# Weighing the last keys' values in 64-row by 32-column tiles, with the sums ahead of the values

### Which function is being tuned?

```python
def _L0_xattn_ref(x, context, Wq, bq, Wk, bk, Wv, bv, Wo, bo):    # L1 alike, with a causal mask
    ...
    scores = jnp.einsum('bhtd,bhcd->bhtc', q, k) / jnp.sqrt(jnp.asarray(d, x.dtype))
    attn = jax.nn.softmax(scores, axis=-1)
    out = jnp.einsum('bhtc,bhcd->bhtd', attn, v)
    out = out.transpose(0, 2, 1, 3).reshape(B, T, D)
    return out @ Wo.T + bo
...
x = x + _L0_xattn_ref(_layernorm(x, axis=-1), ctx_1024, ...)   # 16 heads of 16, 154 keys
x = x + _L0_ffn_ref(_layernorm(x, axis=-1), ...)               # top 2 of 9 experts, silu
x = x + _L1_xattn_ref(_layernorm(x, axis=-1), ctx_1024, ctx_1024, ...)
x = x + _L1_ffn_ref(_layernorm(x, axis=-1), ...)               # first 1024 tokens' pairs, 8 experts, gelu
return x
```

### Which lines change?

The tail matmuls (`vt`, `ont`) read and use 64 rows instead of 128, the ones that aren't zero: array tiles of 64 rows by 32 columns, eight of them, those of `a` = 0 in rows 0 to 63 and those of `a` = 1 in rows 64 to 127. `weigh`'s second argument is now the kind of output: `weigh(u, 0)` makes the sums of all eight pairs, `weigh(u, 1)` the values. Each call issues the eight tail matmuls first (`start=True`), then the main ones. Both signals `pv_mm` now come from `weigh(u, 1)`, and both banks must be free before `weigh(u, 0)`. ScalarE's list has `m_out` and `q_high(n, 0)` ahead of the sums, and DVE's has both `q_bias` and the maxima 4 and 5 ahead of `normalise(p, 0)`, maximum 6 ahead of `normalise(p, 1)`.

```diff
--- before.py
+++ after.py
@@ -784,26 +784,30 @@
                             i = t.matmul(dst, identr, maskM if m < NS else maskT, start=False, stop=True)
                     i.then_inc(s["st_mm"], 1)
 
-                def weigh(u, a):
+                def weigh(u, half):
+
 
 
                     U, b = NU * L + u, u // UB
-                    if a == 0:
+                    if half == 0:
                         pe.wait_ge(s["exped"], ME * (U + 1))
                         pe.wait_ge(s["v_cp"], 4 * (L * NB + b + 1))
-                    if U > 0:
-                        pe.wait_ge(s["oT_in"], 2 * U - 1 + a)
-                    for half in range(2):
-                        for k in range(HP + 1):
+                        if U > 0:
+                            pe.wait_ge(s["oT_in"], 2 * U)
+                    cols = (slice(UN, 2 * UN), slice(0, UN))[half]
+                    for a in range(2):
+                        at = slice(2 * a * TC, 2 * (a + 1) * TC)
+                        for g in range(4):
+                            t.matmul(bO[a][g * TC:(g + 1) * TC, cols], (ont[at, a], vt[at, b, 4 * a + g])[half],
+                                     probs[at, NS + g // 2, g % 2 * UN:(g % 2 + 1) * UN], start=True, stop=False)
+                    for a in range(2):
+                        for k in range(HP):
                             for g in range(4):
                                 j = 4 * a + g
-                                if k < HP:
-                                    w, rows = (vX[:, b, j, k], onm[:, k])[half], probs[:, j, k * UN:(k + 1) * UN]
-                                else:
-                                    w, rows = (vt[:, b, j], ont[:, a])[half], probs[:, NS + g // 2, g % 2 * UN:(g % 2 + 1) * UN]
-                                m = t.matmul(bO[a][g * TC:(g + 1) * TC, half * UN:(half + 1) * UN], w, rows,
-                                             start=k == 0, stop=k == HP)
-                    m.then_inc(s["pv_mm"], 1)
+                                m = t.matmul(bO[a][g * TC:(g + 1) * TC, cols], (onm[:, k], vX[:, b, j, k])[half],
+                                             probs[:, j, k * UN:(k + 1) * UN], start=False, stop=k == HP - 1)
+                        if half == 1:
+                            m.then_inc(s["pv_mm"], 1)
 
                 def output(u, x):
                     U, T = NU * L + u, NT * L + UT * u + x
@@ -1141,10 +1145,10 @@
                     on(n, xnT_out)
                     on(f, rstd1_of)
                     on(f, scale1)
+                    on(e, m_out)
+                    on(n, q_high, 0)
                     on(p, sums_ln, 0)
                     on(p, sums_out, 0)
-                    on(e, m_out)
-                    on(n, q_high, 0)
                     on(p, sums_ln, 1)
                     on(p, sums_out, 1)
                     on(r, x2T_out)
@@ -1544,13 +1548,13 @@
                     on(f, aggr1)
                     on(f, shift1)
                     on(a, peak, 3)
+                    on(n, q_bias, 0)
+                    on(a, peak, 4)
+                    on(a, peak, 5)
+                    on(n, q_bias, 1)
                     on(p, normalise, 0)
-                    on(a, peak, 4)
-                    on(n, q_bias, 0)
-                    on(a, peak, 5)
+                    on(a, peak, 6)
                     on(p, normalise, 1)
-                    on(n, q_bias, 1)
-                    on(a, peak, 6)
                     on(a, peak, 7)
                     on(a, high, 0)
                     on(r, gate)
```

### What did one profiled run look like?

One profiled execution on the slowest core, in us unless ns is written; L12 is line 12 of the kernel. 1 busy time (PEld: TensorE's weight loads), 2 busy tenths in 40 slices (PEclk: granted clock), 3 DMA queues, 4 the chain that ended last, 5 costly groups with the idle time before them and its releaser, 6 DMA issues. The chain is left out here.

```text
span 1001.4 us, 18861 instructions
## 1 busy us (share of the span) xinstructions
PE 869.9 (87%) x6606; PEld 729.2 (73%) x6607; DVE 350.2 (35%) x1013; ACT 366.3 (37%) x748; POOL 235.4 (24%) x298
## 2 busy tenths in 40 slices
PE   6689999973999999999999872898888849999996
PEld 3367777652988899999999641676565629999995
DVE  5266676533311121222122153875755300000000
ACT  2467777641211112121212124476665612222220
POOL 3121133322033200000000342434424001323322
PEclk9589999995999999999999955599899969999999
DMA  7500001106567666656666121121100075666561
GB/s 250 226 1 1 2 27 38 41 25 226 210 205 206 205 222 233 226 204 217 237 225 242 63 102 63 63 86 43 41 24 23 6 304 165 195 166 202 163 199 22
DMA packets 36590, 135.20 MB, mean 135 GB/s; under 512 B 7984, under 2 KB 21296, under 8 KB 26800
## 3 DMA queue, kind: packets, MB, share of 16 engines
q1 hardware_dynamic: 26208, 115.58, 33.2%
q0 software_dynamic: 10320, 18.79, 7.2%
HBM read 115.45 MB, written 18.90 MB: 134 GB/s over the span
## 5 line engine op out<-in xcount | busy, mean ns | idle before, releaser
L954 PE MATMUL bank<-xtT,arena 128*128 128x128 f32 x2496 | 292.4, 277 | 0.0
L954 PEld LDWEIGHTS bank<-xtT,arena 128*128 128x128 f32 x2496 | 287.4, 194 | 0.1
L963 PE MATMUL bank<-arena,hidT 128*128 (+1 forms) x848 | 193.7, 379 | 1.5 <-DVE xy L1606 0.8
L963 PEld LDWEIGHTS bank<-arena,hidT 128*128 128x128 f32 x848 | 156.3, 190 | 20.9 <-issue 2.3
L745 PE MATMUL bank<-fast 96*128 96x308 f32 x256 | 95.0, 385 | 33.6 <-DVE nmax L1400 32.4
L1400 DVE TENSOR_REDUCE nmax<-bank 128x2 f32<-128x308 f32 x224 | 102.3, 470 | 58.2 <-PE bank L745 57.0
L1062 ACT ACTIVATE arena<-bank 128x512 f32<-128x512 f32 x160 | 90.4, 598 | 12.0 <-PE bank L777 6.7
L745 PEld LDWEIGHTS bank<-fast 96*128 96x128 f32 x256 | 51.0, 204 | 57.5 <-DVE nmax L1400 39.0
L1181 ACT COPY xtT<-bank 128x256 f32<-128x256 f32 x63 | 23.5, 372 | 182.2 <-PE bank L639 182.2
L588 POOL DMA_DIRECT2D ffn<-xy x40 | 22.0, 549 | 285.6 <-DVE xy L1603 285.6
L639 PE MATMUL bank<-ident,arena 128*96 128x128 f32 (+2 forms) x384 | 74.1, 307 | 15.0 <-ACT fast L1046 4.8
(11 more groups left out here) (194 smaller groups left out, 1036.3 us busy)
## 6 DMA issues: line engine op xcount, KB each, us to landing
arena<-in_w SPq DMA_DIRECT2D x40, 1408.0 KB, 6.1
arena<-in_u SPq DMA_DIRECT2D x31, 1024.0 KB, 4.9
xy<-rows SPq DMA_DIRECT2D x63, 128.0 KB, 4.9
arena<-in_w SPq DMA_DIRECT2D x9, 768.0 KB, 10.8
ffn<-xy POOLq DMA_DIRECT2D x40, 128.0 KB, 3.8
rows<-xtT SPq DMA_DIRECT2D x17, 128.0 KB, 4.7
pack<-in_pack SPq DMA_DIRECT2D x2, 1024.0 KB, 7.1
out<-X SPq DMA_DIRECT2D x2, 1024.0 KB, 10.9
```

Of the source, the lines that this page charges most:

```text
L954: m = t.matmul(dst, w[:, k, n * P:(n + 1) * P], xtT[:, u, k, :], start=k == 0, stop=k == KC - 1)
L963: m = t.matmul(mY[:, 0:D], hidT[:, u, c * P:(c + 1) * P], arena[:, bass.ds(e * SW[L] + c * D, D)], start=c == 0, stop=c == nk - 1)
```

### How long did it take before?

| | |
|---|---|
| median of 3 runs | 1002.73 us (1002.66 to 1002.74) |
| profiled execution, its own time | 1002.89 us |
| its span | 1001.4 us |
| PE busy | 869.9 us (87%) |
| PEld busy | 729.2 us (73%) |
| DVE busy | 350.2 us (35%) |
| ACT busy | 366.3 us (37%) |
| POOL busy | 235.4 us (24%) |

### What happened to the run time?

Change in run time: -0.64%.

| | before | after |
|---|---|---|
| median | 1002.74 us (1002.66 to 1005.7, 5 runs) | 997.0 us (995.5 to 998.15, 5 runs) |
| ratio, with 95% interval | | 0.9936 [0.9919, 0.9953] |
| span of the profiled execution | 1001.4 us | 995.5 us |

The change is faster by 5.7 us, 0.6%. Timed once more on another chip, whose runs of the kernel before went from 1001.85 to 1008.58 us, it took 998.65 us against 1004.78 us, ratio 0.9949 [0.9931, 0.9966].

The account below looks back on a forecast made before the run. The prediction took TensorE to bound the attention stages where the change acts, except some steps of the second. Its terms, 14 - 5 - 1.6 - 2, gave about 5.5 us gained, so 997.2 us, range 990.5 to 1004.

Parts of the forecast that it names:

- two large terms: Per 16 units of both attentions: 14 us saved by eight tiles side by side, 5 us lost to changes of tile shape.
- what is given back: Losses besides the shape changes: 1.6 us for later sums at pipeline ends, perhaps 2 us in steps held by VectorE or gathers.
- exceptions in the second one: Second attention: some steps aren't TensorE's own; from 700 to 724 us it is busy 18.65 us of 24, VectorE 19.61.
- The gross gain: Weighing's tail matmuls: four groups of 0.44 us become two, saving 0.88 us a unit, 14 us over 16 units.
- The fear that eight instructions in 0.44 us might be the limit of issue: Weighing's tail matmuls: 8 instructions in 0.44 us may already be the issue rate, so nothing saved; about 1008 us.
- The price of a change of shape: Weighing on TensorE: 0.1 to 0.2 us each, two more a unit, about 0.3 us a unit, 5 us in all.
- the later sums at the pipeline's ends: ScalarE has two pairs behind the last matmul instead of one: 0.8 us later at each pipeline's end, 1.6 us in all.
- steps held by others: Attention steps held by VectorE or the gathers give back perhaps 2 us more.
- In mid-pipeline the new order mostly hides it: Away from the pipeline ends, the new order mostly hides the 0.8 us by which ScalarE's sums come later.
- The rival: Weighing's tiles don't overlap or are issue-bound; shape changes and later sums cost 5 to 7 us; about 1008 us; slower: chance 0.16.

### Why was the prediction right?

It forecast 997.2 us, and 997.0 was measured. The mechanism and its two large terms were right. That the two times agree to 0.2 us is luck: the kernel after ranged from 995.5 to 998.15 us, and what is given back was right in its total alone, not in its parts.

**What bounds it.** The prediction had TensorE bound the attention, with exceptions in the second one. That held. The first attention, from the first weighing to the last, went from 137.1 to 133.9 us; from 79 to 213 us TensorE was busy 127.3 us of 134, at the full granted clock. In the second, the chain of work from 640 to 700 us consists mostly of gathers, GpSimd, ScalarE and VectorE, and a faster TensorE gives 0.1 us a step there or nothing.

**The main cause** is the eight 64-row tiles side by side. Sixteen fp32 instructions, which took 0.88 us in two groups of four matmuls, take 0.59 us in one group of eight, change of shape included. With the tail matmuls put back to 128 rows and all else as changed, the kernel took 1003.23 us against 998.65 on the same chip. The new engine lists without the new weighing took 1004.47 against 1005.57 of the kernel before, a ratio of 0.9994 [0.9975, 1.0012]: no gain.

**The gross gain**, 0.88 us a unit and 14 us in all, was taken from groups of 0.44 us, on the bare assumption that all eight tiles run at once. They do. The fear that eight instructions in 0.44 us might be the limit of issue was unfounded: sixteen go in about the same time.

**The price of a change of shape** was estimated at 0.1 to 0.2 us, twice a unit, 5 us in all. Measured: 0.15 us in the change, 0.14 us where the old kernel got three more a call. That leaves 14 - 5 = 9 us by the prediction. The calls came out 0.27 us shorter where nothing interrupts them, 32 x 0.27 = 8.6 us. TensorE's busy time fell by 8.6 us too, but two traces of one kernel differ by 2 to 4 us in that sum (861.3 and 863.2 us with the change), so this closer agreement shows little.

**What is given back** was put at 1.6 us for the later sums at the pipeline's ends and 2 us for steps held by others. The total is near, about 3 of 8.6 us, but its parts are others.

- The later sums cost nothing. The prediction had two pairs of ScalarE operations behind the last matmul of a unit. The first bank's signal comes before the call that makes the values is through, so ScalarE makes the first pair beside the second bank's matmuls and only one pair stands behind the last matmul, as before. From the end of the last weighing to the first matmul of `output` it was 2.85 us before and 2.84 after in the first attention, 1.42 and 1.41 in the second. The end of the first attention in the kernel after, from 212.2 us:

```profile
211.96 0.83 PE L807 MATMUL bank<-arena 128*32 128x256 f32 x12
211.99 0.38 ACT L1073 ACTIVATE arena<-bank 128x256 f32<-128x256 f32 x1 [3.27 <-PE bank L807]
...
212.85 0.38 ACT L1073 ACTIVATE arena<-bank 128x256 f32<-128x256 f32 x1
...
215.63 1.10 PE L818 MATMUL bank<-pack,arena 128*128 128x256 f32 x4 [0.36 <-DVE z L1450]
```

- The new order of the lists costs 0.9 us in the first attention, most of it in one step in which VectorE's small cast stands for 1.25 us beside an addition of GpSimd and TensorE waits 0.55 us behind it. The prediction didn't have this.
- In the second attention the tiles gave 2.3 us in one trace and 0.1 in the other, of 4.3. Part of the loss is the loop through the gathers, as the prediction had it. Part is the granted clock, which it had nothing on: in one of the two traces a stretch of 6.8 us at half clock made a step of 23.1 us one of 25.7. The new order gained 0.8 us in each of the first two steps there, probably because ScalarE copies the maxima earlier, which no run isolates.
- Outside the attentions the two profiled executions differ as well. Together the attentions were 3.2 + 5.4 = 8.6 us shorter and the rest 2.7 us longer, half of it ahead of the first weighing. That starts at 77.5 us before, and at 78.9 and 76.7 in the two traces of the change. So of the 3 us given back a good part can be scatter.

How large the order's net effect is stays open. The whole kernel, changed but with 128-row tails, has a ratio of 0.9987 [0.9971, 1.0002]. In its traces the first attention is 0.9 us longer than before and the second 3.1 us shorter (148.0 against 151.1), yet with the new lists alone the second took 152.0; with one trace of the kernel before, scatter can't be told from gain there.

**"In mid-pipeline the new order mostly hides it"** was right, and more weighty than the prediction made it. The new weighing with the old lists took 1039.22 us, ratio 1.034: without the reordering the tiles would have cost 34 us instead of saving 6. ScalarE stands for the sums while the maxima lie ready, and TensorE waits for the bank that they hold, 11.0 us in the first attention alone. The granted clock was lower there as well, 0.92 from 77 to 231 us.

**The rival**, tiles that don't overlap and 1008 us, wasn't built as such. The old kernel with a 64-row tail but no more tiles side by side than before comes nearest, with three more changes of shape a call and not one, and took 1016.6 us.

### What carries over to other kernels?

Where a contraction is padded with zeros to 128 rows, look for a second such matmul in the other rows and another bank, and issue them back to back: it is the second tile that saves time, not the fewer rows. Each change of tile shape costs, so gather all the tiles of one shape at one place of the call. Moving a signal later means going through every in-order engine that waits for it, and putting whatever is ready ahead of that wait; here the new weighing without it cost 34 us, and the tiles are worth about 5. Count the gain only over the steps that the sped-up engine sets, and read for each stage which chain does.

### What did the runs show of the hardware?

- Eight fp32 matmuls of 64 rows by 32 columns by 256 (16 instructions) take about the time of four of 128 rows by 32 columns (8 instructions), 0.44 us. With half the rows but only four side by side nothing is saved.
- The 16 loads of the 64-row tiles lie within 0.18 us; 16 loads of 128 rows are spread over 0.59 us. The Trainium skill, "TensorE: Matmul & The Clock Gate", section "Part 3: Packing small matmuls — row/col tiling", says that loads overlap running matmuls only in other row groups. The trace of the kernel before doesn't agree: 16 loads of 128 rows start at 163.19 us, while 128-row matmuls are shown as running from 162.09 to 163.59 (their ends are modelled).
- A change between the 128x32 and 64x32 shapes costs TensorE 0.14 to 0.15 us, and no load starts for 0.41 us behind the narrow group.
- A VectorE cast of 128 x 16, 0.17 us alone, took 1.25 us beside a GpSimd addition of 1.27 us and ended with it; another took 0.68 us beside an addition of 0.73.
- The same kernel, after the same stretch with TensorE busy 2.50 of 5.30 us, was granted half the clock for 6.8 us in one execution and the full clock in another, on another chip: 44 TensorE instructions against 72.
